# Scan tiles with the feature outermost in the partitions, shared B and C rows, and a last feed-forward tile by halves of time

## What was changed

The partition of a scan tile is now 4 x feature + state where it was 32 x state + feature. The copies that fill drep, urep and the rows of B and C get the dimension of 32 features outermost in their source; drep and urep are filled block by block (128 partitions each) and no longer quarter by quarter (32 partitions each). The four groups of states go up in the first half of the features and down in the second, so that the two units around the middle share their rows: 7 loads of B and 7 of C in a layer, where there were 8 of each. The rows of B and C are computed as four quarters of time in four groups of 32 partitions, copied by ScalarE as 128 x 128 instead of 32 x 512, and stored to DRAM by four copies instead of one. The last feed-forward tile, 48 features wide, is computed as two halves of time in two groups of 64 partitions (16 of them with zeros in wd). In the second pass of attention one matmul adds the mask for all heads of a bank.

```diff
-        bcrow = xn[0:2 * NS, 0, :]
+        bcrow = xn[:, 0, 0:P]
...
-                loads.append((aneg[n * Q:(n + 1) * Q, l].rearrange("p g b -> p g b"),
+                loads.append((aneg[n:P:4, l].rearrange("p g b -> p g b"),
...
-                dve.tensor_reduce(sum4[:], ident[:].rearrange("p (j i) -> p i j", i=Q), AX.X, ALU.add)
+                dve.tensor_reduce(sum4[:], ident[:].rearrange("p (i j) -> p i j", i=Q), AX.X, ALU.add)
...
         def tiles_of(n):
 
-            return n // 8, n % 8 // 2, 2 * (n % 2)
+            return n // 8, (n // 2 if n < 8 else NG - 1 - n % 8 // 2), 2 * (n % 2)
+
+
+        CH = 2 * NG - 1
+
+        def chunk_of(e, n):
+
+            return CH * e + (n // 2 if n < NS // 2 else n // 2 - 1)
+
+        def units_to(c):
+
+            e, k = divmod(c, CH)
+            return NS * e + (2 * (k + 1) if k < NG - 1 else 2 * (k + 2))
...
             def rows_of(e, first, n):
                 g = tiles_of(n)[1]
-                return bc_dram[e, first + 4 * g:first + 4 * g + 4, :].rearrange(
-                    "n (o t) -> n o t", o=1).broadcast_to([4, Q, T])
+                return bc_dram[e:e + 1, first + 4 * g:first + 4 * g + 4, :].broadcast_to([Q, 4, T])
 
             def u_rows_b(e, l, n, u, half):
-                if half or n % 2:
+                if half or n % 2 or n == NS // 2:
                     return
-                c = u // 2
+                c = chunk_of(e, n)
                 if n == 0:
-                    sp.wait_ge(m_kept, 16 * (e + 1))
+                    sp.wait_ge(m_kept, 16 * NC * (e + 1))
                 if c >= 2:
-                    sp.wait_ge(u_driven, made(2 * (c - 1), False))
-                    if made(2 * (c - 1), True):
-                        sp.wait_ge(u_made, made(2 * (c - 1), True))
+                    sp.wait_ge(u_driven, made(units_to(c - 2), False))
+                    if made(units_to(c - 2), True):
+                        sp.wait_ge(u_made, made(units_to(c - 2), True))
...
-                for j in range(4):
-                    sp.dma_start((drep, urep)[k][h][j * Q:(j + 1) * Q], du_dram[e % 2, k, h].rearrange(
-                        "(b p) t -> p b t", p=Q)).then_inc((d_in, u_in)[k][h], 16)
+                sp.dma_start((drep, urep)[k][h][:, b, :], du_dram[e % 2, k, h, b * Q:(b + 1) * Q, :].rearrange(
+                    "d (o t) -> d o t", o=1).broadcast_to([Q, 4, T])).then_inc((d_in, u_in)[k][h], 16)
 
             def m_keep(i, l):
                 e = RANK[i, l]
                 sp.wait_ge(m_row, e + 1)
-                sp.dma_start(bc_dram[e], bcrow).then_inc(m_kept, 16)
+                for c in range(NC):
+                    sp.dma_start(bc_dram[e, :, c * P:(c + 1) * P], bcrow[c * 2 * NS:(c + 1) * 2 * NS]
+                                 ).then_inc(m_kept, 16)
...
-                project(mb[0:2 * NS, :], wxd[:, l], xc, D, 2 * NS).then_inc(m_bc, 1)
+                for h in range(HF):
+                    for c in range(NC):
+                        last = pe.matmul(mb[c * 2 * NS:(c + 1) * 2 * NS, 0:P], wxd[:, l, h, D:D + 2 * NS],
+                                         xc[:, h, c * P:(c + 1) * P], start=(h == 0), stop=(h == HF - 1))
+                last.then_inc(m_bc, 1)
...
                     for k, head in enumerate(heads):
                         pe.matmul(hb[:, w % 2, k * n:(k + 1) * n], kst[:, a, c * P:(c + 1) * P],
-                                  qst[:, 4 * a + head, c * P:T], start=True, stop=False)
-                        last = pe.matmul(hb[:, w % 2, k * n:k * n + P], identb[:], maskk[:], start=False, stop=True)
-                    last.then_inc(h_st, 1)
+                                  qst[:, 4 * a + head, c * P:T], start=(k == 0), stop=False)
+                    nh = len(heads)
+                    pe.matmul(hb[:, w % 2, 0:nh * n].rearrange("p (k n) -> p k n", k=nh)[:, :, 0:P], identb[:],
+                              maskk[:].rearrange("p (a n) -> p a n", a=1).broadcast_to([P, nh, P]),
+                              start=False, stop=True).then_inc(h_st, 1)
...
+            def h_project(w, m):
+
+                if m < FT - 1:
+                    return project(hb[:, m % 3, :], w, hxn, m * P)
+                for h in range(HF):
+                    for k in range(2):
+                        last = pe.matmul(hb[k * P // 2:(k + 1) * P // 2, m % 3, 0:T // 2], w[:, h, FF - P // 2:FF],
+                                         hxn[:, h, k * T // 2:(k + 1) * T // 2], start=(h == 0), stop=(h == HF - 1))
+                return last
```

More of the change, by code:

```diff
@@ L37, in layered_block_kernel @@
     FR = FF - (FT - 1) * P
+    F0 = P // 2 - FR
+    assert F0 >= 0
     NE, _, EH = W1.shape
@@ L153, in gate_tile @@
         def gate_tile(m):
-            return gb[:, m, :]
+            return gb[:, m, :] if m < FT - 1 else gb[:, m, 0:T // 2]
         hb = ctx.enter_context(nc.psum_tensor("hb", [P, 3, T], F32))
@@ L165, in layered_block_kernel @@
         s_load = sem("s_load")
+        s_wd0 = sem("s_wd0")
         s_b1 = sem("s_b1")
@@ L180, in layered_block_kernel @@
             (wd[:, 0:FT - 1, :], Wd[0, 0:(FT - 1) * P].rearrange("(m p) n -> p m n", p=P)),
-            (wd[0:FR, FT - 1, :], Wd[0, (FT - 1) * P:FF]),
+            (wd[F0:P // 2, FT - 1, :], Wd[0, (FT - 1) * P:FF]),
+            (wd[P // 2 + F0:P, FT - 1, :], Wd[0, (FT - 1) * P:FF]),
             (w2[:], W2.rearrange("(m a) h n -> (a h) m n", a=P // EH)),
@@ L213, in _ @@
             def _(sp):
+                sp.wait_ge(s_wd0, 1)
                 for dst, src in loads:
@@ L262, in link @@
                     dve.wait_ge(s_dve0, count[0])
+                dve.memset(wd[:, FT - 1, :], 0.0).then_inc(s_wd0, 1)
                 for k in range(3):
@@ L413, in layered_block_kernel @@
         h_wd = sem("h_wd")
+        h_tail = sem("h_tail")
         MAXB = [[(0, 0), (P, 2)], [(0, 3)], [(0, 1)]]
@@ L490, in layered_block_kernel @@
                  ("pe", 20, "dl", 0), ("dve", 20, "drive", 0), ("sp", 21, "put", 0, 0), ("sp", 21, "put", 1, 0),
-                 ("sp", 21, "spread", 0, 0), ("sp", 21, "spread", 1, 0), ("pe", 21, "dl", 1),
+                 ("sp", 21, "spread", 0, 0, 0), ("sp", 21, "spread", 0, 0, 1), ("sp", 21, "spread", 0, 0, 2), ("sp", 21, "spread", 0, 0, 3), ("sp", 21, "spread", 1, 0, 0), ("sp", 21, "spread", 1, 0, 1), ("sp", 21, "spread", 1, 0, 2), ("sp", 21, "spread", 1, 0, 3), ("pe", 21, "dl", 1),
                  ("act", 21, "soft", 1), ("sp", 25, "put", 0, 1), ("dve", 26, "step", 1),
                  ("dve", 28, "drive", 1), ("sp", 29, "put", 1, 1), ("act", 31, "diag")]
-        DURING = [("sp", 2, "spread", 0, 1), ("sp", 5, "spread", 1, 1)]
+        DURING = [("sp", 2, "spread", 0, 1, 0), ("sp", 2, "spread", 0, 1, 1), ("sp", 2, "spread", 0, 1, 2), ("sp", 2, "spread", 0, 1, 3), ("sp", 5, "spread", 1, 1, 0), ("sp", 5, "spread", 1, 1, 1), ("sp", 5, "spread", 1, 1, 2), ("sp", 5, "spread", 1, 1, 3)]
         EXPERT = [("sp", 1, "x0"), ("dve", 3, "x1"), ("dve", 5, "centre"), ("pe", 6, "mean"), ("pe", 7, "logits"),
@@ L577, in u_rows_c @@
             def u_rows_c(e, l, n, u, half):
-                if half or n % 2:
+                if half or n % 2 or n == NS // 2:
                     return
-                c = u // 2
+                c = chunk_of(e, n)
                 if c >= 2:
-                    sp.wait_ge(u_weighed, 2 * (c - 1))
+                    sp.wait_ge(u_weighed, units_to(c - 2))
                 sp.dma_start(crow[c % 2][:], rows_of(e, NS, n)
@@ L590, in m_put, with m_spread @@
                              ).then_inc((d_out, u_out)[k][h], 16)
-            def m_spread(i, l, k, h):
+            def m_spread(i, l, k, h, b):
                 e = RANK[i, l]
-                sp.wait_ge((d_out, u_out)[k][h], 16 * (e + 1))
-                if e > 0:
+                if b == 0:
+                    sp.wait_ge((d_out, u_out)[k][h], 16 * (e + 1))
+                if e > 0 and b == 0:
                     last = NS * (e - 1) + 8 * (h + 1)
@@ L672, in u_sum @@
                     return
-                bh, g, _ = tiles_of(n)
+                bh = tiles_of(n)[0]
                 if n == 1:
@@ L684, in u_sum @@
                     last = pe.matmul(yb[k * Q:(k + 1) * Q, bh, :], sum4[:], state[(u - 1 + k // 2) % NR][:, k % 2, :],
-                                     start=False, stop=(g == NG - 1))
+                                     start=False, stop=(n % 8 == 7))
                 last.then_inc(u_summed, 2)
@@ L872, in h_attn_out @@
                 last.then_inc(h_wo, 1)
+            def h_project(w, m):
[6 more added lines that the diff above has]
+                return last
             def h_ffn_gate(j, m):
-                n = P if m < FT - 1 else FR
                 if m == 0:
@@ L879, in h_ffn_gate @@
                     pe.wait_ge(h_gc, FT * j + m - 2)
-                project(hb[0:n, m % 3, :], wg, hxn, m * P, n).then_inc(h_g, 1)
+                h_project(wg, m).then_inc(h_g, 1)
             def h_ffn_up(j, m):
```

(35 more changed lines are left out.)

## What the kernel has to compute

```python
def ssm(xc, wx, a_log, dskip):             # xc: [1, 512, 256], N = 16 states
    proj = xc @ wx
    delta = jax.nn.softplus(proj[..., :D])
    Bi = proj[..., D:D + N]
    Ci = proj[..., D + N:]
    A = -jnp.exp(a_log)
    a_bar = jnp.exp(delta[..., None] * A)
    b_bar = delta[..., None] * Bi[:, :, None, :]

    def step(h, inp):
        a, bb, xt, ct = inp
        h = a * h + bb * xt[..., None]
        y = jnp.sum(h * ct[:, None, :], axis=-1) + dskip * xt
        return (h, y)
...
def ffn(x, wg, wu, wd):                    # wg, wu: 256 x 688
    return jax.nn.silu(x @ wg) * (x @ wu) @ wd
...
x = x + _L0_attn_ref(_layernorm(x, axis=-1), ...)  # 1 attention layer with ffn, 3 mamba layers
x = x + _L0_ffn_ref(_layernorm(x, axis=-1), ...)   # 8 experts
```

## Baseline

| | before |
|---|---|
| median of 3 runs | 9549.7 us |
| profiled execution, its own time | 9535.16 us |
| its span | 9533.3 us |
| TensorE matmul busy | 7340.5 us (77%) |
| VectorE busy | 7225.0 us (76%) |
| GpSimd busy | 6463.2 us (68%) |
| ScalarE busy | 5376.3 us (56%) |
| mean granted TensorE clock | 0.877 |
| moved by DMA | 1094.34 MB, mean 115 GB/s |

### One profiled run, no edit

One profiled execution on the slowest core, in us unless ns is written; L12 is line 12 of the kernel. 1 busy time (PEld: TensorE's weight loads), 2 busy tenths in 40 slices (PEclk: granted clock), 3 DMA queues, 4 the chain that ended last, 5 costly groups with the idle time before them and its releaser, 6 DMA issues.

```text
span 9533.3 us, 91191 instructions
## 1 busy us (share of the span) xinstructions
PE 7340.5 (77%) x29328; PEld 2724.9 (29%) x29328; DVE 7225.0 (76%) x8477; ACT 5376.3 (56%) x8387; POOL 6463.2 (68%) x2701
## 2 busy tenths in 40 slices
PE   5677788777778777788777788877788877788854
PEld 2222233222223222333222233322232322233311
DVE  2477887877878777878777778777878777778774
ACT  2455566555566565566565566565556565556542
POOL 0376676766777766777766677766677766677684
PEclk8788899888899888899888899888889888889876
DMA  2345544545554444454445454445554444554441
GB/s 51 72 118 123 120 122 116 124 110 122 122 125 118 119 113 119 120 127 117 117 117 121 118 128 117 116 118 120 122 123 115 116 119 119 122 123 121 110 121 53
DMA packets 664080, 1094.34 MB, mean 115 GB/s; under 512 B 73816, under 2 KB 208656, under 8 KB 663568
## 3 DMA queue, kind: packets, MB, share of 16 engines
q1 hardware_dynamic: 663600, 1088.51, 46.9%
HBM read 909.53 MB, written 178.78 MB: 114 GB/s over the span
## 4 chain that ended last, share of the span: by engine, by line
DMA 23%; issue 20%; POOL 19%; PE 18%; DVE 10%; SPq 6%; ACT 4%; POOLq 0%; DVEq 0%; ACTq 0%
POOL state L1376 11%; DMA crow<-bc_rows 11%; POOL state L1388 8%; DMA brow<-bc_rows 8%; PE mb L662 6%; SPq L604 4%; PE hb L662 3%; DVE state L1181 3%; PE hb L771 2%; DMA delta_input<-delta_pad 2%; DMA qk_parts<-parts 2%; DVE parts L1303 2%; DVE state L1174 1%; PE hb L667 1%; PE yb L684 1%
## 5 line engine op out<-in xcount | busy, mean ns | idle before, releaser
L1376 POOL TENSOR_TENSOR state<-state,crow 128x1024 f32<-128x1024 f32 x1536 | 3705.0, 2420 | 1076.7 <-DVE state L1181 814.2
L1181 DVE TENSOR_TENSOR_SCAN state<-dk,state 128x512 f32<-128x512 f32 x3072 | 3656.1, 1212 | 677.3 <-POOL state L1388 332.2
L1388 POOL TENSOR_TENSOR state<-urep,brow 128x1024 f32<-128x1024 f32 x1152 | 2819.4, 2448 | 1933.2 <-DMA brow<-bc_rows 1317.3
L932 ACT ACTIVATE dk<-drep,aneg 128x511 f32<-128x511 f32 x3072 | 2084.8, 686 | 1680.6 <-DVE state L1181 1667.4
L684 PE MATMUL yb<-state,sum 128*32 128x512 f32 x6144 | 927.4, 679 | 434.2 <-POOL state L1376 434.2
L827 PE MATMUL hb<-kst,qst 96*128 96x128 bf16 (+3 forms) x2048 | 609.6, 362 | 650.4 <-DMA kst<-qk_parts 403.0
L1303 DVE TENSOR_REDUCE parts<-hb 128x1 f32<-128x128 f32 (+3 forms) x2048 | 843.4, 479 | 318.3 <-PE hb L829 315.4
L662 PE MATMUL mb<-xn,win 128*128 128x512 f32 x1536 | 845.7, 678 | 63.7 <-DVE xn L1202 45.5
L662 PE MATMUL mb<-xc,wxd 128*128 128x512 f32 (+1 forms) x1152 | 690.2, 731 | 264.7 <-DVE delta_pad L1219 161.7
L1108 ACT ACTIVATE prob<-hb 128x512 f32<-128x512 f32 (+1 forms) x1408 | 716.4, 559 | 82.7 <-PE hb L850 67.0
L1174 DVE TENSOR_TENSOR state<-urep,brow 128x1024 f32<-128x1024 f32 x384 | 648.2, 1688 | 0.0
(11 more groups left out here) (161 smaller groups left out, 9677.1 us busy)
## 6 DMA issues: line engine op xcount, KB each, us to landing
drep<-delta_input SPq DMA_DIRECT2D x768, 256.0 KB, 5.5
urep<-delta_input SPq DMA_DIRECT2D x768, 256.0 KB, 8.3
brow<-bc_rows SPq DMA_DIRECT2D x768, 256.0 KB
crow<-bc_rows SPq DMA_DIRECT2D x768, 256.0 KB
qst<-qk_parts SPq DMA_DIRECT2D x192, 256.0 KB, 9.3
delta_input<-delta_pad SPq DMA_DIRECT2D x192, 256.0 KB, 5.0
delta_input<-mA SPq DMA_DIRECT2D x192, 256.0 KB, 4.0
qk_parts<-parts SPq DMA_DIRECT2D x32, 1152.0 KB, 8.7
```

Source lines behind the costliest of these rows:

```text
L932: act.activation(dk[:, half, 1:T], drep[bh][:, b + half, 1:T], ACT.Exp, scale=aneg[:, l, g, k:k + 1]).then_inc(u_decay, 1)
L1181: dve.tensor_tensor_scan(v, dk[:, half, :], v, 0.0, ALU.mult, ALU.add).then_inc(u_scanned, 1)
L1376: pool.tensor_tensor(v[:], v[:], over_halves(crow[c % 2][:]), ALU.mult).then_inc(u_weighed, 1)
L1388: pool.tensor_tensor(state[u % NR][:], urep[bh][:, b:b + 2, :], over_halves(brow[c % 2][:]), ALU.mult).then_inc(u_driven, 1)
```

## A guess before measuring

No engine was full in the scan; late row copies of B and C stopped GpSimd. Waits of 1317.3 - 286.6 + 261.7 = about 1292 us, counted at 60%, give about 775 us: 8775 us predicted, between 8300 and 9250.

## On the chip

Change in run time: -3.0%.

The changed kernel takes 9254.62 us (median of 4 runs, 9251.23 to 9273.19) against 9546.17 us: a ratio of 0.9699, 95% interval 0.9683 to 0.9716. It is 292 us faster, where 771 us were forecast from the same median, and it lies 5 us above the upper end of the range. The profiled execution takes 9251.23 us, its span is 9249.4 us; VectorE is busy 7346.7 us, GpSimd 6488.7, TensorE 7103.7, at a mean granted clock of 0.885.

A forecast was written before the change was run, and what follows sets the result against it.

The forecast's parts named there:

- Main cause of the gain: In the scan, row copies of B and C lack engines; features outermost gives 16 instead of 4; about 1292 us can go.
- counting 60% of the waits as time: GpSimd's waits for rows of B and C in the scan: 60% of about 1292 us becomes time, about 775 us.
- the start of 286.6 us: One GpSimd wait for rows of B, at the kernel's start; 286.6 of 1317.3 us, subtracted from what can go.
- bursts at the layers' starts: Delta and input copies at each layer's start stay; no own size, part of the reason for counting 60%.
- will sooner meet VectorE's scan and TensorE's sums: In the scan, GpSimd meets these waits sooner once rows are in time; no own size, part of counting 60%.
- The terms set to nothing: Last feed-forward tile's halves, merged masks, shorter row copy on ScalarE: work mostly hidden behind the scan, counted as nothing.
- the dropped eighth of row copies: One row copy in eight is dropped; counted as part of the about 775 us, with no size of its own.
- The fear that four short stores would put 2 us in front of each layer: Store to bc_rows as four copies: some 2 us before each of 96 layers, rows still late, about 9740 us; slower 0.05.

## Afterwards

### Why the prediction was right in its cause and wrong in its size

**Main cause of the gain: right.** The forecast was that the copies of B and C rows are late because they do not get all DMA engines, and that the new partition order cures it. With that order alone in the old kernel the time was 9313.24 us, 234 of the 292 us. With the old order kept and each row copy split into four single-row copies it was 9312.57 us, so the new way of filling drep and urep is not what did it. Everything else of the change without the new order gave 9529.35 us, 18 us below the old kernel. In the traces two copies of 256 KB ran at 2 tenths of the 16 DMA engines and about 100 GB/s before, and at 9 tenths and about 400 GB/s after. The Trainium skill ("DMA: Bandwidth & Descriptors", the section on why a DMA increments its semaphore by 16) says that the slowest dimensions of the two sides decide how many engines share a copy; worked out by that rule it is 4 of 16 before and 16 after. The trace agrees, with about a quarter and nearly all.

**The step that failed: counting 60% of the waits as time.** The forecast took 60% of 1292 us, 775 us, where 1292 us were all of GpSimd's waits for rows but the start of 286.6 us. Measured, 292 us became time, 23% of the 1292. About half of the miss lies in each of two sizes.

First, less of the wait went than was listed. 887 us went (from 1579.0 to 691.6 us); 60% of that would have been 532 us. Besides the start (276.9 us), two single waits near the two ends of the run stay, of 64.9 and 59.7 us. In both, the rows were stored to DRAM only 18 and 19 us, and their copy issued 5 and 6 us, before the wait ended: these are waits for rows that did not exist yet, booked on the copy by the profile. And 31 waits of about 8 us stay, once a sample, for a row copy that is issued right behind attention's query and key copies and the fills of drep and urep (245.7 us); the rows of C make 34.6 us. The forecast named bursts at the layers' starts as what would stay, but gave them no size of their own.

Second, of the 887 us that went, a third at most became time (292 us), and with the new order alone about a quarter (234 of 894 us). GpSimd's idle time fell by 309 us only, since its wait for VectorE's scan rose by 198 us, its wait for TensorE's sums by 221 us, and 165 us of other idle time came. GpSimd's list of waits says where GpSimd stands still, and not that the kernel stands still with it. How much of a wait is time differs by layer, as the kernel with the new order alone shows: the layer with attention lost 15.2 us of waits for rows and became 4.8 us shorter, the one with the feed-forward part lost 3.1 us and became 0.8 us shorter, and the one with the experts lost 9.3 us and became no shorter (97.7 against 96.8 us; 96.5 in the kernel with single-row copies). The forecast did name this ("will sooner meet VectorE's scan and TensorE's sums"); for this and the bursts together it took off 40%, where the two took 77%.

**The limit behind it.** Once rows are in time, the bytes of the scan's copies set no pace: with an eighth of them in all four kinds of scan copies the kernel took 9253.57 us, 1 us less than with all. Nor did any cut on one engine bring much: taking 1549 us of work from VectorE gave 199 us, 1716 us from GpSimd gave 133 us, 648 us from TensorE's matmuls 245 us. Work of several samples is interleaved by a fixed order and each engine waits for the others at many places, so that one engine's relief is mostly handed on as another wait. That VectorE's program alone is the new limit is ruled out, since its cut brought half of the 400 us that this would have meant. For the chain through TensorE's projections the question stays open: that cut took 648 us off TensorE where 1500 were meant, and brought the most. What also stays open is what holds the layer with the attention work at 110 us, since none of these cuts moved it by more than 2 us and attention itself was not cut. A candidate that no run tried is attention's key copies, for which TensorE still waits 339.1 us, once a sample.

**The terms set to nothing.** The halves of the last feed-forward tile, the merged masks and the rows by quarters were counted as nothing on their own, and the dropped eighth of row copies as part of the 775 us. Together these gave about 59 us on top of the new order. Which of them was not tried. The fear that four short stores would put 2 us in front of each layer did not come true: the whole change is faster than the new order alone, and a short store lands in 1.9 us where the long one took 4.7.

### What to carry to other kernels

When a copy holds an engine up, look at the DMA view of just those microseconds: here a share that stood flat at a quarter of the engines meant that the copy's form, and not its bytes, was the matter, and a different outermost dimension, or four copies for one, cured it. Then look when the copy was issued: a wait of 65 us that ends 5 us after the copy's issue is not the copy's. Before counting a wait that will go, ask what the chain would be without it: take the lengths of the stages and what the other engines still have to do there, since one engine's list of waits says nothing of that: here a third at most of the wait that went came through, and in one layer of three next to nothing did. A run in which the suspected transfers carry an eighth of their bytes tells in one go how much there is to gain from faster ones.

### What was not expected of the hardware

- Cutting TensorE's projections to half their columns lowered the mean granted clock from 0.885 to 0.810. A 128 x 256 matmul took 379 ns at best and 796 ns at worst in that kernel, the 128 x 512 one 592 ns at best and 1222 ns at worst in the kernel after, so half the columns is not half the time even at best. TensorE's busy time fell by 648 us instead of the 1500 us expected. The matmuls into yb, which were not cut, went from 669 to 713 ns in the mean.
- Four single-row copies to 32 partitions each brought the same time as one copy with 32 features outermost, although in a window of 6 us their rate peaked at 205 GB/s and averaged about 135 GB/s over the 3.6 us in which they ran, where the new order reaches about 400.
- Halving VectorE's scans gave about the same in the kernel before (182 us) as in the kernel after (199 us), so long scans cost about as much time beside late rows as without them.
